# Jumping over the general path ahead of the last steps instead of at the flag's branch

**Trace summary.** The page is one execution under the profiler, slowest core; times in us unless marked ns, Lnnn a source line. Parts: engine busy times, 40 slices in busy tenths (PEclk is TensorE's granted clock), DMA queues, the critical chain, the costliest instruction groups (busy, mean ns, idle before and its releaser), DMA issues.

```text
span 55.2 us, 1105 instructions; the slowest of 8 cores (53.4 to 55.2 us)
## 1 busy us (share of the span) xinstructions
PE 47.0 (85%) x391; PEld 36.6 (66%) x392; DVE 38.3 (69%) x103; ACT 32.4 (59%) x66; POOL 13.2 (24%) x33
## 2 busy tenths in 40 slices
PE   2999995989999987997919999999999686679920
PEld 2999974866756856883709999888887253237610
DVE  0700889596089199469841988999999999149970
ACT  0900827032399668025924799999999999600520
POOL 4300008998000000400049999200000000000000
DMA  0479999989999999999999999999999999992264
GB/s 0 82 220 288 277 269 322 344 145 89 85 85 90 88 88 74 83 86 93 88 85 83 93 77 74 98 72 87 86 89 80 88 85 81 85 76 15 60 228 107
DMA packets 3752, 6.41 MB, mean 116 GB/s; under 512 B 673, under 2 KB 2209, under 8 KB 3618
## 3 DMA queue, kind: packets, MB, share of 16 engines
q0 software_dynamic: 2592, 3.15, 72.2%
q1 hardware_dynamic: 1008, 3.12, 19.2%
q10 hardware_dynamic: 146, 0.07, 0.6%
HBM read 15.24 MB, written 0.52 MB: 285 GB/s over the span
## 4 chain that ended last, share of the span: by engine, by line
PE 34%; DMA 32%; DVE 18%; POOL 6%; issue 3%; ACT 3%; DVEq 0%
DMA f_w_linear<-wl 32%; PE f_bank L266 11%; PE f_bank L323 7%; PE f_bank L271 4%; PE f_bank L308 4%; PE f_bank L315 3%; POOL f_w_linear L247 3%; PE f_bank L286 3%; DVE f_x L558 2%; DVE f_x_less L555 2%; DVE f_bn L563 2%; DVE f_seen L503 2%; DVE f_xq L572 2%; POOL f_rms L258 2%; DVE f_e L632 2%
## 5 line engine op out<-in xcount | busy, mean ns | idle before, releaser
L351 PE MATMUL f_bank<-f_x_T,f_w_gating 128*128 128x256 fp8e4 (+1 forms) x160 | 14.4, 251 | 0.0
L351 PEld LDWEIGHTS f_bank<-f_x_T,f_w_gating 128*128 128x128 fp8e4 x160 | 13.0, 98 | 1.3
L381 PE MATMUL f_bank<-f_w_linear,f_acts 128*128 128x384 fp8e4 (+1 forms) x64 | 8.2, 274 | 1.9 <-DMA f_w_linear<-wl 1.8
L381 PEld LDWEIGHTS f_bank<-f_w_linear,f_acts 128*128 128x128 fp8e4 x64 | 4.6, 98 | 5.5 <-DMA f_w_linear<-wl 4.0
L323 PE MATMUL f_bank<-s_W,f_h_T 128*128 128x256 f32 x32 | 7.7, 390 | 0.0
L266 PE MATMUL f_bank<-f_idle 128*128 128x128 bf16 x66 | 6.3, 285 | 1.0 <-DVE f_idle L512 1.0
L266 PEld LDWEIGHTS f_bank<-f_idle 128*128 128x128 bf16 x66 | 6.0, 135 | 1.0 <-DVE f_idle L512 1.0
L323 PEld LDWEIGHTS f_bank<-s_W,f_h_T 128*128 128x128 f32 x32 | 5.6, 190 | 1.5 <-DVE f_h_T L548 0.5
L247 POOL DMA_DIRECT2D f_w_gating<-wg x8 | 4.6, 607 | 6.5 <-DMA s_x_t<-x 6.5
L503 DVE SCALAR_TENSOR_TENSOR f_seen<-f_w_gating,f_seen 128x512 uint32<-128x512 uint32 x8 | 5.5, 684 | 0.0
L247 POOL DMA_DIRECT2D f_w_linear<-wl x10 | 5.4, 545 | 0.0
(11 more groups left out here) (93 smaller groups left out, 58.9 us busy)
## 6 DMA issues: line engine op xcount, KB each, us to landing
f_w_gating<-wg POOLq DMA_DIRECT2D x8, 256.0 KB, 17.6
s_x_t<-x SPq DMA_DIRECT2D x2, 512.0 KB, 5.9
s_W<-W SPq DMA_DIRECT2D x1, 1024.0 KB, 11.2
f_w_linear<-wl POOLq DMA_DIRECT2D x3, 192.0 KB, 15.6
s_first<-first SPq DMA_DIRECT2D x1, 546.0 KB, 8.5
out<-f_e SPq DMA_DIRECT2D x2, 192.0 KB, 2.0
f_w_linear<-wl POOLq DMA_DIRECT2D x2, 96.0 KB, 17.4
f_w_linear<-wl POOLq DMA_DIRECT2D x3, 64.0 KB, 17.9
```

Source lines behind the costliest of these rows:

```text
L351: mm = pe.matmul(dst[j % 2][:, i * OWN + r0:i * OWN + r1], w[:, g, k, i * P:(i + 1) * P], x_T[:, k, r0:r1], start=(k == 0), stop=(k == KD ...
L381: mm = pe.matmul(y_ps[c * OT + t], acts8[:, k, t * P:(t + 1) * P], w8_linear[c][:, k, :], start=(k == 0), stop=(k == HB - 1))
```

**Old kernel.**

| | before |
|---|---|
| median of 3 runs | 56.29 us (56.11 to 57.02) |
| time of the profiled execution | 56.61 us |
| span of the slowest core (core 4) in it | 55.2 us |
| spans of the eight cores | 53.4 to 55.2 us |
| busy: TensorE, VectorE, ScalarE, GpSimd | 85%, 69%, 59%, 24% |
| instruction fetches, packets and MB (two queues) | 4 and 0.07, 2 and 0.02 |

**Task.**

```python
LRELU_ALPHA, MASK_VAL = 0.2, -1e10
# adj is layernorm(x): so large a mask that a row attends, in nearly every case, to its maximum alone
def gat_layer(x, adj, W, a_self, a_neigh, b):
    feat = einsum('nf,hfo->hno', x, W)
    e = leaky_relu(attn_self[:, :, None] + attn_neigh[:, None, :], LRELU_ALPHA)
    e = e + MASK_VAL * (1.0 - adj)[None, :, :]
    out = einsum('hnm,hmo->hno', softmax(e), feat) + b[:, None, :]
    return elu(out.transpose(1, 0, 2).reshape(N, -1))
adj = layernorm(x)                                        # per batch entry, x: (4, 512, 512)
x = x + gat_layer(gat_layer(ctx_512, adj, W0, ...), adj, W1, ...)
h = layernorm(x)
x = x + qdot(gelu(qdot(h, w_gating[0])) * qdot(h, w_gating[1]), w_linear)   # fp8 in, bf16 out, hidden 2048
```

**Modification.** The end of each engine's fast program becomes a function of its own (`sync_end`, `tensor_end`, `scalar_end`, `vector_end`). At the point before it each engine jumps without a condition to a new block "ends", which stands behind the general program; the early hint belongs to this jump. In "ends" come the last steps, the wait for the flag, its load and the branch, now without a hint: "redo" lies behind it in the stream, "done" directly ahead. VectorE jumps between `bad` and the third addition, SyncE ahead of its third store, ScalarE ahead of the fourth store, TensorE ahead of the sum of the flag. GpSimd gets a wait for the last output part before its jump. The `nop` of four engines in "done" goes.

```diff
@@ -206,6 +206,12 @@
             k, n, c = WL_PARTS[i]
             return w8_linear[c][:, k:k + n, :].rearrange("p k d -> p (k d)"), wl_loaded[i]
 
+        def store(engine, i):
+
+            t, c0, c1 = Y_PARTS[i]
+            engine.wait_ge(out_ready, i + 1)
+            engine.dma_start(T["out"][t * P:(t + 1) * P, c0:c1], out_t[:, t, c0:c1]).then_inc(stored, 16)
+
         def sync_program(sp):
             def load_x(i):
                 sp.dma_start(x_t[:, i * XT:(i + 1) * XT, :].rearrange("p t d -> p (t d)"), T["x"][i]).then_inc(x_loaded[i], 16)
@@ -216,9 +222,11 @@
             sp.dma_start(W1[:, :, :], T["W1"]).then_inc(W1_loaded, 16)
             announce(sp)
             sp.wait_ge(wl_loaded[STORE_PIECE], 16)
-            for i, (t, c0, c1) in enumerate(Y_PARTS[:-1]):
-                sp.wait_ge(out_ready, i + 1)
-                sp.dma_start(T["out"][t * P:(t + 1) * P, c0:c1], out_t[:, t, c0:c1]).then_inc(stored, 16)
+            for i in range(OT):
+                store(sp, i)
+
+        def sync_end(sp):
+            store(sp, OT)
 
         def gpsimd_program(pool):
             G = nc.gpsimd
@@ -258,6 +266,7 @@
             G.tensor_tensor(rms[:, :], mean_squares[:, :], half[:, 0:NT], ALU.pow).then_inc(rms_ready, 1)
             for piece in pieces[EARLY_LOADS:]:
                 load_weights(piece)
+            pool.wait_ge(y_ready, len(Y_PARTS))
 
         def tensor_program(pe):
             def keep_warm(n, free_bank):
@@ -383,6 +392,7 @@
                     if first + n == HB:
                         mm.then_inc(y_ready, 1)
 
+        def tensor_end(pe):
             pe.wait_ge(bad_ready, 1)
             pe.matmul(ok_ps[0:1, 0:1], bad[:, 0:1], ones[:, 0:1], start=True, stop=False)
             for i in range(LATE):
@@ -475,9 +485,15 @@
                 act.wait_ge(loaded, 16)
                 act.wait_ge(squared, PAIRS // 2 + i)
                 A.activation(square[:, 0, 0:values.shape[1]], values, ACT.Square, accum_out=late_sumsq[:, i:i + 1]).then_inc(squared, 1)
-            t, c0, c1 = Y_PARTS[-1]
-            act.wait_ge(out_ready, len(Y_PARTS))
-            act.dma_start(T["out"][t * P:(t + 1) * P, c0:c1], out_t[:, t, c0:c1]).then_inc(stored, 16)
+
+        def scalar_end(act):
+            store(act, OT + 1)
+
+        def add_rows(dve, i):
+
+            t, c0, c1 = Y_PARTS[i]
+            dve.wait_ge(y_ready, i + 1)
+            nc.vector.tensor_tensor(out_t[:, t, c0:c1], y_ps[i], x1[:, t, c0:c1], ALU.add).then_inc(out_ready, 1)
 
         def vector_program(dve):
             V = nc.vector
@@ -625,12 +641,6 @@
                 V.tensor_copy(acts8[:, s * PAIR:(s + 1) * PAIR, :].rearrange("p k n -> p (k n)"), act16[:, s % 2, :],
                               saturate=True).then_inc(acts_ready, 1)
 
-            def add_rows(i):
-
-                t, c0, c1 = Y_PARTS[i]
-                dve.wait_ge(y_ready, i + 1)
-                V.tensor_tensor(out_t[:, t, c0:c1], y_ps[i], x1[:, t, c0:c1], ALU.add).then_inc(out_ready, 1)
-
             see(f"g{PAIRS - 1}")
             for i in range(5):
                 see(f"l{i}")
@@ -639,8 +649,8 @@
             step(V.tensor_scalar(ok[:, NT:], sumsq[:, :], SQUARES_MAX, None, ALU.is_lt))
             step(V.tensor_reduce(ok_min[:, :], ok[:, :], AX.X, ALU.min))
             mark(V.tensor_scalar(known_bad[:, :], ok_min[:, :], -BAD, BAD, ALU.mult, ALU.add))
-            add_rows(0)
-            add_rows(1)
+            add_rows(dve, 0)
+            add_rows(dve, 1)
             for piece in ("l5", "l6"):
                 dve.wait_ge(weights(piece)[1], 16)
             see_words(w8_linear[1][:, 0:8, :].rearrange("p k d -> p (k d)"))
@@ -648,8 +658,11 @@
             step(V.tensor_reduce(big[:, :], seen[:, 0:256], AX.X, ALU.max))
             V.scalar_tensor_tensor(out=bad[:, :], in0=big[:, :], scalar=BIG_SCALE, in1=known_bad[:, :],
                                    op0=ALU.mult, op1=ALU.add).then_inc(bad_ready, 1)
-            add_rows(2)
-            add_rows(3)
+
+        def vector_end(dve):
+            V = nc.vector
+            add_rows(dve, 2)
+            add_rows(dve, 3)
             dve.wait_ge(bad_summed, 1)
             V.tensor_scalar(bad_flag[0:1, 0:1], ok_ps[0:1, 0:1], SQUARES_MAX, 0.5, ALU.is_lt, ALU.is_lt).then_inc(flag_ready, 1)
 
@@ -658,6 +671,14 @@
         tensor_program(nc.tensor)
         scalar_program(nc.scalar)
         vector_program(nc.vector)
+
+    def ends():
+        sync_end(nc.sync)
+        tensor_end(nc.tensor)
+        scalar_end(nc.scalar)
+        vector_end(nc.vector)
+
+    return ends
 
 
 def dense_program(nc, T, S, sem, stored):
@@ -1003,22 +1024,24 @@
 
             hints.append((engine, engine.mark_branch_hint_location()))
 
-        fast_program(nc, T, S, sem, bad_flag, flag_ready, stored, announce)
-        for engine in engines:
-            engine.wait_ge(flag_ready, 1)
-        redo = nc.values_load(bad_flag[0:1, 0:1], min_val=0, max_val=1,
-                              skip_runtime_bounds_check_because="VectorE writes the result of a comparison, 0 or 1")
+        ends = fast_program(nc, T, S, sem, bad_flag, flag_ready, stored, announce)
         for engine, far in hints:
-            engine.br_cond(redo > 0, "redo", "done").branch_hint(far)
+            engine.br("ends").branch_hint(far)
         with nc.body("redo"):
             for engine in engines:
                 engine.wait_ge(stored, 16 * FAST_STORES)
             nc.all_engine_barrier()
             dense_program(nc, T, S, sem, stored)
             nc.br("joined")
+        with nc.body("ends"):
+            ends()
+            for engine in engines:
+                engine.wait_ge(flag_ready, 1)
+            redo = nc.values_load(bad_flag[0:1, 0:1], min_val=0, max_val=1,
+                                  skip_runtime_bounds_check_because="VectorE writes the result of a comparison, 0 or 1")
+            for engine in engines:
+                engine.br_cond(redo > 0, "redo", "done")
         with nc.body("done"):
-            for engine in (nc.scalar, nc.vector, nc.tensor, nc.gpsimd):
-                engine.nop()
             nc.sync.wait_ge(stored, 16 * FAST_STORES)
             nc.br("joined")
         nc.switch_bb("joined")
```

**Forecast.** The end was taken as bounded by one chain: VectorE's bad value and last two additions, ScalarE's last store, SyncE's wait for its landing. 0 saved, likeliest 0.1 added: 56.29 + 0.1 = 56.4 us, range 55.9 to 57.2 us.

**After the run.** Slower: a run takes 2.9% more time than it did.

| | before | after |
|---|---|---|
| median | 56.20 us (55.94 to 57.02, 4 runs) | 57.86 us (57.38 to 57.91, 4 runs) |
| ratio | | 1.0292, 95% interval 1.0213 to 1.0371 |
| time of the profiled execution | 56.61 us | 57.91 us |
| span of the slowest core in it | 55.2 us (core 4) | 56.5 us (core 0) |
| spans of the eight cores | 53.4 to 55.2 us | 54.5 to 56.5 us |

A forecast was written before the change was run, and what follows sets the result against it.

The forecast's parts named there:

- Taking the far jump away from the flag's branch is worth nothing, as the end waits for the store.: Kernel's end: on SyncE at most the branch's 0.06 us and its load saved, inside 0.9 us of slack; 0 saved.
- On ScalarE, TensorE, GpSimd and SyncE the new jump falls into waits and so costs nothing.: Ahead of these four engines' last steps: the new jump falls into waits; no time added.
- On VectorE the jump adds 0.08 to 0.39 us, likeliest 0.1.: Between bad value and third addition, on the chain: the jump adds 0.08 to 0.39 us, likeliest 0.1.
- The sum.: Whole kernel: 0 saved and 0.08 to 0.39 us added, likeliest 0.1; 56.29 + 0.1 = 56.4 us.
- The strongest counter-case: Behind VectorE's jump: code fetched while the chain waits, 1.7 us, giving 58.0 us; held unlikely, slower by over 2% 0.14.

**Why the prediction was wrong.**

The main cause: the early far jumps set off instruction fetches while the last stores are on their way, and these fetches hold back a part of the last store's packets. The kernel ends only when that store has landed: the last packet ended 2.01 us after the issue on the slowest core, instead of 1.26 before. With VectorE left in line and only the other four engines jumping early, so with no gap on VectorE at all, the kernel took 57.78 us against 56.23, 1.55 of the 1.66 us that the change costs. With SyncE, ScalarE and GpSimd jumping several microseconds earlier instead, and TensorE in line too, it took 56.37 against 56.55 us, no change. With TensorE's jump moved ahead as well the kernel took 61.40 us, because TensorE then stood behind its jump, but from the issue of the last store to the end it took 1.68 us, as in the kernel before.

Point by point:

- *Taking the far jump away from the flag's branch is worth nothing, as the end waits for the store.* Right. SyncE had 0.9 us of slack there, and a kernel with an extra jump and an unhinted branch behind the flag took 56.12 us, ratio 0.9986 (0.9950 to 1.0023).
- *On ScalarE, TensorE, GpSimd and SyncE the new jump falls into waits and so costs nothing.* This step failed. The jump instructions did stand where these engines wait. I asked what the jump does to its own engine's instructions, and not what traffic it starts. In the kernel before, four fetches of 8 to 16 KB start about a microsecond behind the far jump, at 55.22 us on the slowest core, with the last store's packets through at 54.76. In the kernel after they run from 53.32 to 54.72 us, the store leaves at 54.00, and its last packet ends 2.01 us after the issue instead of 1.26. From the issue of the last store to the end of the span the median of the cores went from 1.72 to 2.68 us. Packets held up come in portions: with one fetch early at most 9 of the store's 144 packets were late, with three 27 on six of eight cores, with four 14 to 36. 144 over the profile's 16 DMA engines is 9, so one fetch holds up one DMA engine's share. The records don't name the DMA engine; that the two share one is read from these counts and from the order: with VectorE's jump alone, on core 4, the fetch ended at 53.91 us, nine packets of SyncE's last store followed until 54.19 us, and then the last store's nine until 54.48 us. On the six cores with late packets in that run the store's last packet ended 0.57 to 0.66 us after the fetch. On the two others the fetch had ended 0.73 and 0.75 us after the store's issue, before its first packet, and no packet was late.
- *On VectorE the jump adds 0.08 to 0.39 us, likeliest 0.1.* The place was right, the size wrong: I took the recorded duration of a branch, 0.084 us on VectorE and 0.388 us on TensorE's load side, for its cost. The record is 0.076 us, but the next addition started 0.46 us after the bad value instead of 0.08 us before it, and the last store was issued 0.55 us later relative to it, alike on all cores. With VectorE's jump alone the kernel took 57.09 us, 0.86 us more: this delay and the one early fetch.
- *The sum.* The two costs don't add. Medians from the bad value's end to the end of the span: 2.15 us before, 3.21 with VectorE's jump alone, 3.57 with the other four's alone, 3.65 with all. Where the fetches hold the store anyway, leaving 0.55 us earlier gains next to nothing: the 0.1 us between the last two is far inside the spread of the cores, and the kernels took 57.78 and 57.86 us.
- *The strongest counter-case: the code behind VectorE's jump has to be fetched while the chain waits, 58.0 us.* The time came out near, 57.86 us, but the mechanism was another. The gap on VectorE is the same 0.46 us on all cores, wherever the fetches lay, and not 1.7 us. With VectorE's jump alone its fetch started 1.02 to 1.39 us behind the bad value, when the two additions had been done since 0.95 us behind it: the chain did not wait for it. That the time came near the forecast of this case is luck; the fetches were paid for by the store.

The page "DMA: Bandwidth & Descriptors" of the Trainium skill, section "Queues, rings and completion order", states that a DMA engine takes turns between its queues and drains a whole packet, typically some 9 to 17 descriptors, from one before it switches. The trace agrees if a record of the profile is one descriptor, so that the nine records of a store on one DMA engine are one such packet: the fetch, SyncE's nine and ScalarE's nine followed each other as whole groups on core 4 (until 53.91, 54.19 and 54.48 us).

The page "Runtime: NRT & Kernel Launch" of the Trainium skill, section "Instruction fetch mechanics", states that each sequencer fetches the next page over a DMA queue of its own, in blocks of 16 KiB. The trace agrees in part: the fetches run on DMA queues of the kind "instruction", but all of a core's stand under two of them (8 and 14), and whether each sequencer has its own the records don't say. In size it shows one packet of 16 KB and three of 8 KB at the end of each core, and the measurement decides.

What stays open: with all five jumps early the late packets run on until 0.7 to 1.3 us after the last fetch has ended (54.72 against 56.01 us on the slowest core), longer than with one early fetch. On the slowest core 12 of the 256 packets of 512 bytes of the last two stores took 0.1 to 0.3 us instead of 0.03; in the kernel before none took over 0.05. Why isn't shown, nor which fetch held back which packets there. Why VectorE needs 0.46 us behind a jump whose record lasts 0.076 isn't shown either, nor why the four 8 KB rows added to the kernel before, which went out as 128 small packets, delayed the store's last packet to 1.7 to 3.1 us after the issue.

**What to carry to other kernels.**

A far jump had two prices here that its record doesn't show: the gap behind it on its own engine (0.46 us on VectorE), and the instruction fetch that it sets off, beside whatever transfer is then in flight. With VectorE's jump alone the fetch came 1.2 to 1.5 us behind the jump; with jumps several microseconds earlier, while weights were streaming in, 2.5 us or more behind it. Before moving one, find the instruction packets in the DMA view and ask which transfer they will now meet. Just ahead of the last store it cost 1.66 us here; behind the store, or several microseconds ahead of it on SyncE, ScalarE and GpSimd, it cost nothing.

**Not expected of the hardware.**

- A jump at an engine's waiting point, with a hint, isn't free everywhere: on TensorE its record was 0.43 to 1.65 us in the kernel after, beside the chain (TensorE has only the flag's sum left to do, and no store waits for that), and 4.6 to 6.2 us when it stood in the stream of weights, where it raised the kernel from 56.55 to 61.40 us. On the other engines it was 0.05 to 0.08 us in both.
- Single packets of 8 to 16 KB took 0.3 to 2.1 us each at the end of the kernels, and one was enough on one core to make a 64 KB store land at 2.8 instead of 1.7 us.
